# Global attention in a four-part layer kernel: column sums of every second block on VectorE, and a new planned order

## The chip, the cores and the metric

The kernel runs on one core of one Trainium2 chip. The metric is the device time of one execution in microseconds (us). The kernel before takes 2231.05 us, the median of three runs (2231.03, 2231.05 and 2246.01).

## What is computed

The input is 16 sequences of 256 tokens with 128 features. The reference adds two parallel branches to the normalised input, twice. Cut to what matters here:

```
x  = L0_attn_x                                       # (16, 256, 128)
xn = layernorm(x)
x  = x + mamba(xn) + experts(xn)                     # selective scan; 8 experts, top 1
xn = layernorm(x)
x  = x + global_attention(xn) + local_layers(xn)     # local_layers: two layers of window attention and gated MLP

# global_attention, 16 heads of 8 features, per sequence:
q, k    = l2norm(q), l2norm(k)
g       = arccos(clip(q @ k.T, -1 + 1e-7, 1 - 1e-7))
score   = (1 + g) ** (-3.2)
n_r     = sum(score, axis=-1);  n_c = sum(score, axis=-2)
k_tilde = score / n_r[:, None] / n_c[None, :]
probs   = k_tilde / max(sum(k_tilde, -1), 1e-12)
out     = probs @ v
```

The change concerns `n_c`, the sum over the queries for each key, and the power that makes `score`.

## The kernel before

The sequences are worked in 8 pairs of 512 tokens. Each pair passes through four kinds of work: the selective scan (units named `m_...`, VectorE's 128x1024 products and scans), the experts (`e_...`, 46 weight tiles that are loaded by routing), the global attention (`g_...`) and two local layers (`shift`, `qkv`, ... `down`). Units of several pairs and kinds run interleaved, so that each engine finds work while another unit waits.

**The order.** The order on each engine is not written by hand. `all_units` (L157) makes a list of 3,290 units with a due time and their predecessors; `durations` (L127) and the table `STAGES` (L59) give the time of each stage on its engine; `LANDS` is the time after a stage until its result can be used; `LATER` and `STREAM` are offsets on the due times by kind of unit and by stream; `SWITCH` is the price put on ScalarE for changing its activation table; `CLOCK` divides the matmul times. `schedule` (L394) plays the engines forward: whenever an engine is free it takes, among the stages that are ready, the one with the earliest due time. The five engine programs are then written out in this order, with semaphores between them. Each engine works through its own list strictly in turn.

**The global attention.** A block is 4 heads of one sequence; there are 8 blocks for a pair and 64 in all. Within a block, keys lie on the 128 partitions (two key tiles, `kt`) and the 256 queries in the free dimension, so one block is a tile of 128x2048. The steps of a block are `g_score` (TensorE at L1063, clipping on VectorE at L1607), `g_ln` (two logarithms on ScalarE, L1351 and L1353), `g_sub` (GpSimd, L1823), `g_tan` (tanh and arctangent, L1359 and L1362), `g_pow` (ScalarE: a logarithm at L1369, then eight exponentials at L1374), `g_av` (VectorE: a reciprocal at L1616 and two products at L1619 that scale the values; then TensorE at L1077) and `g_ev`, `g_avT`. The eight exponentials are one for each head and key tile, 128x256 each, because each also leaves the sum of its 256 results in one column of `vt`: these are the column sums `n_c`. Two buffers alternate (`la[m % 2]`, `vt[m % 2]`), so that block m + 2 starts its logarithm only when block m has passed TensorE's L1077.

Of the kernel before, what the change touches and what calls it, by code (L numbers as in the profile page):

```python
# [6 lines left out]
ALU = mybir.AluOpType  # L7
ACT = mybir.ActivationFunctionType
AX = mybir.AxisListType

P = 128
SEQS, L, DM = 16, 256, 128
# [22 lines left out]
GH, GD = 16, 8  # L35
HB = 4
# [35 lines left out]
    "g_ev": [("ACT", 0.6)], "g_avT": [("PE", 0.44), ("DVE", 1.05)], "g_oT": [("PE", 0.44), ("ACT", 0.6)],  # L72
    "g_out": [("PE", 0.89), ("DVE", 0.68)], "out": [("DVE", 0.69), ("SP", 0.1)], "zeros": [("DVE", 0.34)],
    "shift": [("PE", 0.22), ("ACT", 0.97)], "norm": [("DVE", 0.17), ("ACT", 0.5)], "qn": [("DVE", 1.22)], "heads": [("PE", 0.88), ("ACT", 1.03)],
    "score": [("PE", 1.0), ("DVE", 0.61)], "pt": [("PE", 2.32), ("ACT", 0.7)], "pv": [("PE", 0.64)], "on": [("DVE", 0.78)],
    "oT": [("PE", 0.44), ("ACT", 0.6)], "wo": [("PE", 1.83), ("DVE", 0.42)], "ln": [("PE", 0.69), ("DVE", 0.77), ("ACT", 0.54)],
    "ln2": [("DVE", 0.72)], "lnT": [("PE", 0.22), ("DVE", 0.54)], "up": [("PE", 0.86)], "gelu": [("ACT", 1.2)],
    "hid": [("DVE", 0.48)], "down": [("PE", 1.34), ("DVE", 0.42)],
}

LANDS = {"PE": 0.27, "ACT": 0.12, "DVE": 0.12, "SP": 4.5, "POOL": 0.15}
LOAD_TIME = 1.29
CLOCK = 0.88

DUAL = ("m_du", "m_bx", "m_scan", "m_hc", "m_fin", "qn", "g_hd")
POOLED = ("g_sub", "qkv")

NEEDS = {"e_ln": "ln", "e_route": "ln", "m_weights": "ln", "m_dt": "ln", "m_ex": "ln", "f_ln": "ln", "g_norm": "ln", "g_ln": "ln", "g_pow": "ln",
         "norm": "ln", "pt": "ln", "ln": "ln", "m_in": "silu", "g_tan": "tan", "gelu": "gelu"}
SWITCH = 127.0  # L90

LATER = {"down": 9, "e_down": 27, "e_lg": -177, "e_ln": 421, "e_load": -1379, "e_place": 30, "e_pre": -533, "e_route": -824,
         "e_scat": 827, "e_store": -1322, "e_tr": 261, "e_up": 40, "e_xn": -205, "e_xt": -160, "f_ln": 337, "f_tr": -1175,
         "f_xn": 125, "f_yg": 758, "g_av": 86, "g_avT": -766, "g_ev": -1332, "g_hd": -30, "g_ln": 728, "g_norm": -329, "g_oT":
         355, "g_out": 176, "g_pow": 587, "g_qkv": 73, "g_score": 51, "g_sq": 85, "g_sub": 1181, "g_tan": 60, "gelu": -398,
         "heads": 45, "hid": -32, "l_weights": 124, "ln": -103, "ln2": 5, "lnT": -6, "m_B": 636, "m_C": -449, "m_bx": 56,
         "m_dt": 27, "m_du": -6, "m_ex": -11, "m_fin": 286, "m_hc": 82, "m_in": -32, "m_load": 285, "m_out": -1531, "m_scan":
         1342, "m_sum": 17, "m_turn": -313, "m_weights": -862, "m_xp": 1631, "norm": -9, "oT": -3, "on": -102, "out": 152,
         "pt": -29, "pv": 73, "qkv": 47, "qn": -92, "score": -1, "shift": -37, "up": -72, "wo": 32, "x_load": 78, "zeros": 451}

STREAM = {("e", 0): 131, ("e", 1): 87, ("e", 2): 61, ("e", 3): 65, ("e", 4): 580, ("e", 5): 193, ("e", 6): 235,
# [13 lines left out]

LOADED = [15.0, 24.0]

# [9 lines left out]
def durations(unit):  # L127
    u, n, b, k = unit
    if u == "e_xt" and n >= GJ[1]:
        return [("PE", 0.11), ("DVE", 0.22)]  # L130
    if u == "e_up" and n >= GJ[1]:
        return [("PE", 0.89), ("DVE", 0.82)]
    if u == "m_in":
        return [("PE", 0.86), ("ACT", 0.62)] if k % 2 else [("PE", 0.86), ("DVE", 3.15), ("ACT", 0.62)]
    if u == "e_scat":
        return [("POOL", 1.5 * TT * (GP[n + 1] - GP[n]))]
    if u == "qkv":
        return [("PE", 0.86), ("ACT", 0.6)] if k % 3 else [("PE", 1.72), ("ACT", 1.02), ("DVE", 3.6), ("POOL", 2.36)]
    return STAGES[u]
# [4 lines left out]


def stages(unit):
    return [(e, time / CLOCK if e == "PE" else time) for e, time in durations(unit)]


def stream(unit):  # L150
# [396 lines left out]
def build(nc, d, out):  # L547
    ctx = ExitStack()
    with ctx:
# [9 lines left out]
        t, a, v, g, s = nc.tensor, nc.scalar, nc.vector, nc.gpsimd, nc.sync  # L559
# [90 lines left out]
        vt = [sb(f"vt{k}", [P, 2, HB, 32])[:] for k in range(2)]  # L650
# [38 lines left out]
        la = [a1.get(HB, 512) for _ in range(2)]  # L689
# [7 lines left out]
        oT, oo, hid, ga, hn, h2T = [], [], [], [], [], []  # L697
# [14 lines left out]
        for x_, y_ in ((a0, a0), (a2, a3)):  # L712
            q = len(wE)
# [14 lines left out]
        for q in range(2):  # L728
# [11 lines left out]
            for x_, y_ in ((seg, d["segment"]), (stp, d["steps"])):  # L740
# [15 lines left out]
        v_own, a_own = sem("v_own"), sem("a_own")  # L756
        nv, na = Tally(), Tally()
# [19 lines left out]
        p_gs, v_gs, a_ln, g_sub, a_at, v_vt, p_av, a_av = (sem("p_gs"), sem("v_gs"), sem("a_ln"), sem("g_sub"), sem("a_at"), sem("v_vt"),  # L777
                                                        sem("p_av"), sem("a_av"))
# [453 lines left out]
        def scalar_program():  # L1232
            for u, i, b, k in order(plan, "ACT"):
                unit = (u, i, b, k)
                n = i
                l = i % LAY
# [22 lines left out]
                elif u == "e_xt":  # L1259
                    a.wait_ge(p_xt, i + 1)  # L1260
                    q = tile_group(i)
# [3 lines left out]
                elif u == "e_up":  # L1265
                    a.wait_ge(p_h, i + 1)
                    q = tile_group(i)
# [33 lines left out]
                elif u == "m_ex":  # L1301
                    q, c = divmod(k, CH)
# [8 lines left out]
                    for j in range(NG):  # L1311
                        e = a.activation(dA[k % 2][:, j].rearrange("p (s l) -> p s l", s=2)[:, :, 1:],  # L1312
                                         dtv[:, c].rearrange("p (s l) -> p s l", s=2)[:, :, 1:], ACT.Exp,
                                         scale=a_neg[:, c, q * NG + j:q * NG + j + 1])
# [49 lines left out]
                elif u == "g_pow":  # L1364
# [3 lines left out]
                    a.wait_ge(a_own, arctan_done[m])  # L1368
                    a.activation(at, at, ACT.Ln, bias=one_b[:, 1:2], scale=-2.0).then_inc(a_own, na.up())  # L1369
                    a.wait_ge(a_own, na.n)  # L1370
                    for hi in range(HB):
                        for kt in range(2):
                            part = at[:, hi, kt * L:(kt + 1) * L]
                            e = a.activation(part, part, ACT.Exp, scale=-3.2, accum_out=vt[m % 2][:, kt, hi, GD + 2:GD + 3])  # L1374
                    e.then_inc(a_at, 1)
                elif u == "g_ev":
                    m = BLOCKS // 2 * i + 2 * b + k
# [67 lines left out]
        def vector_program():  # L1445
            for u, i, b, k in order(plan, "DVE"):
# [162 lines left out]
                elif u == "g_av":  # L1609
# [3 lines left out]
                    if m >= 2:  # L1613
                        v.wait_ge(p_av, m - 1)
                    w = vt[m % 2]
                    v.reciprocal(w[:, :, :, GD], w[:, :, :, GD + 2]).then_inc(v_own, nv.up())  # L1616
                    v.wait_ge(v_own, nv.n)
                    for kt in range(2):
# [385 lines left out]
```

## Time and profile of the kernel before

| | |
|---|---|
| median of three runs | 2231.05 us |
| the profiled execution, its own time | 2229.43 us |
| span of the profiled execution, first to last instruction | 2227.9 us |
| TensorE matmul busy | 1918.6 us (86%) |
| VectorE busy | 1749.3 us (79%) |
| ScalarE busy | 1716.7 us (77%) |
| GpSimd busy | 606.3 us (27%) |
| mean granted TensorE clock | 0.892 of full |

Busy time is the time in which at least one instruction of that engine ran. No single engine fills the span. The first 250 us hold the routing, the first scans and the first experts. From 250 to 1900 us all kinds of work run side by side. After 1900 us the scans have ended, and the last pairs' attention and local layers remain.

### The profile page before, as it was taken

To read this page: it belongs to the slowest core of one execution; us is meant where nothing else is said; L and a number is where in the kernel's file an instruction comes from. 1 tells how busy PE (TensorE), PEld (TensorE's weight loads), DVE (VectorE), ACT (ScalarE), POOL (GpSimd) and SP (SyncE) were. 2 spreads that over 40 slices of the span, in tenths; PEclk is the share of its full clock that TensorE was granted. 3 is DMA by queue.
4 is the path that set the end of the run, shared out by engine and by line. 5 is a ranking of instruction groups with operands and counts; after the bars stand their busy time and mean duration, and the time that the engine had idled before them with its cause. 6 is when DMAs were issued, how large, how long until landed. Compare 5 with 4: busy or idle time off the path is not lost.

```text
span 2227.9 us, 37707 instructions
## 1 busy us (share of the span) xinstructions
PE 1918.6 (86%) x13746; PEld 1454.8 (65%) x13746; DVE 1749.3 (79%) x2649; ACT 1716.7 (77%) x2817; POOL 606.3 (27%) x272
## 2 busy tenths in 40 slices
PE   3677988989897889898889987899789989899997
PEld 2564766778575667667666666667666767676776
DVE  4889897675899889869976799779987898856553
ACT  2446787838887478897888989887888787897987
POOL 2351222222231033421242223403233132313221
PEclk9788888999998988999888998999889998898989
DMA  7651112442111111011200121011100111000000
GB/s 238 223 181 54 48 57 72 131 144 69 59 63 48 49 44 57 30 40 48 67 17 4 49 62 53 11 53 39 62 11 11 62 54 48 1 1 6 1 1 6
DMA packets 67687, 126.74 MB, mean 57 GB/s; under 512 B 8852, under 2 KB 40276, under 8 KB 67380
## 3 DMA queue, kind: packets, MB, share of 16 engines
q1 hardware_dynamic: 61808, 113.19, 16.2%
q0 software_dynamic: 2816, 7.21, 0.9%
q10 hardware_dynamic: 2884, 3.93, 0.5%
q8 instruction: 114, 1.87, 0.4%
q14 instruction: 65, 0.53, 0.1%
HBM read 111.46 MB, written 12.85 MB: 56 GB/s over the span
## 4 chain that ended last, share of the span: by engine, by line
PE 39%; DVE 25%; issue 17%; ACT 14%; DMA 2%; SPq 2%; POOL 0%; DVEq 0%; another core or an unknown queue 0%; ACTq 0%; POOLq 0%
PE ps L815 6%; DVE hB L1536 5%; PE ps L1063 4%; PE ps L1123 3%; DVE hB L1530 3%; PE ps L1159 2%; DVE hB L1542 2%; PE ps L1195 2%; ACT L810 2%; PE ps L1013 2%; PE ps L1166 2%; PE ps L1165 2%; DVE lss L1659 2%; DVE rb L1666 2%; ACT arena L1374 2%
## 5 line engine op out<-in xcount | busy, mean ns | idle before, releaser
L1823 POOL TENSOR_TENSOR arena<-arena 128x1024 f32<-128x1024 f32 x128 | 345.8, 2724 | 755.9 <-ACT arena L1353 755.8
L1827 POOL TENSOR_TENSOR arena<-arena,rb 128x1024 f32<-128x1024 f32 x64 | 166.2, 2596 | 672.0 <-DVE rb L1666 672.0
L1536 DVE TENSOR_TENSOR_SCAN hB<-dA,hB 128x1024 f32<-128x1024 f32 x128 | 316.7, 2479 | 0.7 <-ACT dA L1312 0.5
L815 PE MATMUL ps<-w_ident,arena 128*128 128x128 f32 x879 | 158.4, 333 | 104.9 <-DVE arena L1469 30.7
L815 PEld LDWEIGHTS ps<-w_ident,arena 128*128 128x128 f32 x879 | 127.5, 173 | 136.3 <-issue 81.2
L1374 ACT ACTIVATE arena<-arena 128x256 f32<-128x256 f32 x512 | 205.4, 402 | 2.0
L1312 ACT ACTIVATE dA<-mv,w_A_log 128x510 f32<-128x510 f32 x256 | 168.5, 712 | 49.3 <-DVE hB L1536 48.6
L1123 PE MATMUL ps<-w_l_wqkv,arena 128*128 128x512 f32 x384 | 196.3, 640 | 10.5 <-DVE nmx L1684 6.2
L810 ACT ACT_TABLE_LOAD x147 | 188.6, 1283 | 15.3 <-issue 12.7
L1530 DVE TENSOR_TENSOR hB<-BC,mv 128x1024 f32<-128x1024 f32 x128 | 189.3, 1483 | 13.8 <-PE ps L1013 10.8
L1607 DVE TENSOR_SCALAR arena<-ps 128x1024 f32<-128x1024 f32 x128 | 155.2, 1217 | 40.6 <-PE ps L1063 40.5
L1542 DVE TENSOR_TENSOR hB<-hB,BC 128x1024 f32<-128x1024 f32 x128 | 186.5, 1458 | 0.4
L1013 PE MATMUL ps<-w_ident,hB 128*128 128x128 f32 x1024 | 153.2, 298 | 34.5 <-DVE hB L1542 33.2
L1063 PE MATMUL ps<-gqT,gkT 8*128 8x256 f32 x1024 | 160.6, 460 | 21.6 <-issue 4.2
L1351 ACT ACTIVATE arena<-arena,one_b 128x2048 f32<-128x2048 f32 x64 | 127.9, 1999 | 64.3 <-DVE arena L1607 59.8
L1013 PEld LDWEIGHTS ps<-w_ident,hB 128*128 128x128 f32 x1024 | 129.6, 156 | 53.6 <-DVE hB L1542 43.9
L1426 ACT ACTIVATE PT<-ps 128x640 f32<-128x640 f32 x128 | 89.1, 696 | 73.7 <-PE ps L1166 55.8
L1684 DVE TENSOR_REDUCE nmx<-ps 128x4 f32<-128x512 f32 x128 | 87.5, 684 | 69.9 <-PE ps L1147 69.7
L1166 PE MATMUL ps<-ident_q,nmx 128*128 128x192 f32 x512 | 132.3, 341 | 0.0
L1063 PEld LDWEIGHTS ps<-gqT,gkT 8*128 8x128 f32 x1024 | 97.4, 212 | 51.3 <-issue 34.9
L1353 ACT ACTIVATE arena<-arena,one_b 128x2048 f32<-128x2048 f32 x64 | 128.2, 2003 | 2.1
L1369 ACT ACTIVATE arena<-arena,one_b 128x2048 f32<-128x2048 f32 x64 | 127.7, 1995 | 0.1
(222 smaller groups left out, 4554.6 us busy)
## 6 DMA issues: line engine op xcount, KB each, us to landing
BC<-bc_d SPq DMA_DIRECT2D x128, 512.0 KB
BC<-in_experts SPq DMA_DIRECT2D x16, 514.0 KB
arena<-in_experts SPq DMA_DIRECT2D x15, 514.0 KB
mv<-in_experts SPq DMA_DIRECT2D x15, 514.0 KB, 3.6
arena<-in_x SPq DMA_DIRECT2D x8, 256.0 KB, 5.6
xnT_d<-arena SPq DMA_DIRECT2D x8, 256.0 KB, 4.9
hB<-xnT_d SPq DMA_DIRECT2D x8, 256.0 KB
x<-in_x SPq DMA_DIRECT2D x8, 256.0 KB, 4.0
```

What stands on the lines that cost most here:

```text
L810: a.preload_act_table_set(names[0])
L815: return t.transpose(out_, in_, ident[0:k, 0:k])
L1013: e = t.matmul(lb()[:, tt * P:(tt + 1) * P], hB[k % 2][:, j, tt * P:(tt + 1) * P], ident, is_transpose=True, start=q == j == tt == 0, stop ...
L1063: e = t.matmul(lb(z)[:, kt * L:(kt + 1) * L], gkT[32 * hi:32 * hi + GD, hb, kt * P:(kt + 1) * P], gqT[32 * hi:32 * hi + GD, hb], start=Tru ...
L1123: e = t.matmul(lb(z), hT1[b][:, tt * P:(tt + 1) * P], w_lqkv[:, l, (w + z) * INNER:(w + z + 1) * INNER], start=True, stop=True)
L1166: e = t.matmul(lb(z)[:, P:SC], top[1], ident_q[:], start=False, stop=True)
L1312: e = a.activation(dA[k % 2][:, j].rearrange("p (s l) -> p s l", s=2)[:, :, 1:], dtv[:, c].rearrange("p (s l) -> p s l", s=2)[:, :, 1:], A ...
L1374: e = a.activation(part, part, ACT.Exp, scale=-3.2, accum_out=vt[m % 2][:, kt, hi, GD + 2:GD + 3])
L1530: v.tensor_tensor(hB[k % 2], Bb[q % 2], bc(du[:, c:c + 1], [P, NG, T]), ALU.mult).then_inc(v_bx, 1)
L1536: v.tensor_tensor_scan(hf, flat2(dA[k % 2]), hf, 0.0, ALU.mult, ALU.add).then_inc(v_scan, 1)
L1542: v.tensor_tensor(hB[k % 2], hB[k % 2], Cb[q % 2], ALU.mult).then_inc(v_hc, 1)
L1823: g.tensor_tensor(la[m % 2][:, half], la[m % 2][:, half], cl[m % 2][:, half], ALU.subtract).then_inc(g_sub, 1)
```

## The change

In the blocks with odd index within their sequence (k = 1 and 3 of 0 to 3; 32 of the 64 blocks), ScalarE makes the power in one exponential of 128x2048 that leaves no sums. VectorE makes the eight sums of the block in one `tensor_reduce` ahead of its reciprocal. The other 32 blocks keep the eight exponentials. The tables of the planner change with it: `g_pow` of an odd block is set to 3.96 us instead of 5.34 on ScalarE, `g_av` to 2.82 instead of 0.53 on VectorE; VectorE's `score`, and its share of `e_xt` and `e_up` for the second group of experts, are set longer; results on ScalarE and VectorE land later by 0.09 and 0.08 us, and the same time is taken off the stage (`OVERLAP`); the price of changing the activation table goes from 127 to 147; all the offsets in `LATER` and `STREAM` are new. So the order on each engine is another one.

```
-    "score": [("PE", 1.0), ("DVE", 0.61)], ...
+    "score": [("PE", 1.0), ("DVE", 0.68)], ...
...
-LANDS = {"PE": 0.27, "ACT": 0.12, "DVE": 0.12, "SP": 4.5, "POOL": 0.15}
+LANDS = {"PE": 0.27, "ACT": 0.21, "DVE": 0.2, "SP": 4.5, "POOL": 0.15}
 LOAD_TIME = 1.29
 CLOCK = 0.88
+OVERLAP = {"ACT": 0.09, "DVE": 0.08}
...
-SWITCH = 127.0
+SWITCH = 147.0
-LATER = {"down": 9, "e_down": 27, "e_lg": -177, ...
+LATER = {"down": 23, "e_down": 18, "e_lg": -138, ...
-STREAM = {("e", 0): 131, ("e", 1): 87, ...
+STREAM = {("e", 0): 81, ("e", 1): 58, ...
...
     if u == "e_xt" and n >= GJ[1]:
-        return [("PE", 0.11), ("DVE", 0.22)]
+        return [("PE", 0.11), ("DVE", 0.28)]
     if u == "e_up" and n >= GJ[1]:
-        return [("PE", 0.89), ("DVE", 0.82)]
+        return [("PE", 0.89), ("DVE", 1.12)]
...
+    if u == "g_pow" and k % 2:
+        return [("ACT", 3.96)]
+    if u == "g_av" and k % 2:
+        return [("DVE", 2.82), ("PE", 1.0)]
...
 def stages(unit):
-    return [(e, time / CLOCK if e == "PE" else time) for e, time in durations(unit)]
+    return [(e, time / CLOCK if e == "PE" else time - OVERLAP.get(e, 0.0)) for e, time in durations(unit)]
...
                     a.wait_ge(a_own, na.n)
-                    for hi in range(HB):
-                        for kt in range(2):
-                            part = at[:, hi, kt * L:(kt + 1) * L]
-                            e = a.activation(part, part, ACT.Exp, scale=-3.2, accum_out=vt[m % 2][:, kt, hi, GD + 2:GD + 3])
+                    if k % 2:
+                        e = a.activation(at, at, ACT.Exp, scale=-3.2)
+                    else:
+                        for hi in range(HB):
+                            for kt in range(2):
+                                part = at[:, hi, kt * L:(kt + 1) * L]
+                                e = a.activation(part, part, ACT.Exp, scale=-3.2, accum_out=vt[m % 2][:, kt, hi, GD + 2:GD + 3])
                     e.then_inc(a_at, 1)
...
                     w = vt[m % 2]
+                    if k % 2:
+                        v.tensor_reduce(w[:, :, :, GD + 2].rearrange("p y h -> p h y"), la[m % 2].rearrange("p h (y q) -> p h y q", y=2), AX.X,
+                                        ALU.add).then_inc(v_own, nv.up())
+                        v.wait_ge(v_own, nv.n)
                     v.reciprocal(w[:, :, :, GD], w[:, :, :, GD + 2]).then_inc(v_own, nv.up())
```

## Rows read from the trace of the kernel before

**Rows 1.** The page's busy line, and span with mean granted clock of the core.

```profile
PE 1918.6 (86%) x13746; PEld 1454.8 (65%) x13746; DVE 1749.3 (79%) x2649; ACT 1716.7 (77%) x2817; POOL 606.3 (27%) x272
core 0: 2227.9 us, clock 0.892
```

**Rows 2.** Busy time by three stretches: stretch, length, busy us, clock, DMA, GB/s.

```profile
0.00:250.00 250.00, 165.50 (x921) 124.96 (x921) 191.85 (x328) 112.69 (x219) 86.89 (x64) 0.83 0.50 159
250.00:1900.00 1650.00, 1455.23 (x10579) 1104.07 (x10571) 1372.20 (x1978) 1326.37 (x2145) 435.69 (x173) 0.90 0.17 52
1900.00:2228.00 328.00, 297.87 (x2256) 225.80 (x2254) 185.22 (x344) 277.68 (x454) 83.75 (x35) 0.90 0.01 3
```

**Rows 3.** The chain that ended last: shares by engine, then by line.

```profile
PE 39%; DVE 25%; issue 17%; ACT 14%; DMA 2%; SPq 2%; POOL 0%; DVEq 0%; another core or an unknown queue 0%; ACTq 0%; POOLq 0%
PE ps L815 6%; DVE hB L1536 5%; PE ps L1063 4%; PE ps L1123 3%; DVE hB L1530 3%; PE ps L1159 2%; DVE hB L1542 2%; PE ps L1195 2%; ACT L810 2%; PE ps L1013 2%; PE ps L1166 2%; PE ps L1165 2%; DVE lss L1659 2%; DVE rb L1666 2%; ACT arena L1374 2%
```

**Rows 4.** Same busy columns, five stretches of 100 us.

```profile
300.00:400.00 100.00, 80.78 (x533) 61.74 (x533) 81.30 (x116) 75.91 (x126) 29.03 (x12) 0.79 0.20 60
600.00:700.00 100.00, 85.83 (x629) 65.15 (x628) 96.54 (x94) 83.94 (x130) 30.05 (x13) 0.90 0.19 61
1300.00:1400.00 100.00, 84.85 (x651) 64.55 (x649) 94.70 (x108) 90.12 (x145) 31.13 (x11) 0.88 0.17 53
1700.00:1800.00 100.00, 93.32 (x679) 69.06 (x679) 76.84 (x128) 75.06 (x126) 16.28 (x7) 0.95 0.13 41
2000.00:2100.00 100.00, 94.61 (x702) 70.36 (x701) 54.43 (x96) 82.66 (x130) 28.57 (x12) 0.91 0.01 4
```

**Rows 5.** The eight exponentials, by stretch: busy ScalarE, instructions (16 a block).

```profile
250.00:1900.00 1650.00, 168.52 (x816) 0.90 0.17 52
1900.00:2228.00 328.00, 42.92 (x208) 0.90 0.01 3
```

**Rows 6.** One block's eight exponentials in the chain: start, us, what.

```profile
1991.22 3.30 ACT arena L1374 x16
```

**Rows 7.** Groups by line: busy us, mean ns, idle before; ScalarE's 128x2048 and 128x256.

```profile
L1374 ACT ACTIVATE arena<-arena 128x256 f32<-128x256 f32 x512 | 205.4, 402 | 2.0
L1362 ACT ACTIVATE arena<-arena 128x2048 f32<-128x2048 f32 x64 | 122.3, 1911 | 2.0
```

**Rows 8.** Groups by line: VectorE's sums and maxima over the free dimension.

```profile
L1659 DVE TENSOR_REDUCE lss<-arena 128x16 f32<-128x1024 f32 x64 | 77.5, 1210 | 47.2 <-ACT arena L1400 47.2
L1684 DVE TENSOR_REDUCE nmx<-ps 128x4 f32<-128x512 f32 x128 | 87.5, 684 | 69.9 <-PE ps L1147 69.7
```

**Rows 9.** One line each: duration ns min/median/max, first and last start.

```profile
L1659 DVE TENSOR_REDUCE lss<-arena x64: 1187/1210/1223, 179.4 to 2153.6; 128x16 f32<-128x1024 f32 x64
L1530 DVE TENSOR_TENSOR hB<-BC,mv x128: 1198/1218/7798, 62.2 to 1914.3; 128x1024 f32<-128x1024 f32 x128
```

**Rows 10.** Waits around the scaled values: total us, times, longest us.

```profile
DVE vt L1616 <- ACT arena L1374: 15.6, 7, 5.3
PE ps L1077 <- DVE vt L1619: 5.0, 4, 3.2
PE ps L1077 <- ACT arena L1374: 1.9, 1, 1.9
```

**Rows 11.** TensorE's longest waits after 250 us, same columns.

```profile
PE ps L1013 <- DVE hB L1542: 23.9, 21, 3.1
PE ps L815 <- DVE arena L1676: 22.7, 10, 4.7
PE ps L815 <- DVE arena L1698: 18.5, 11, 4.1
...
PE ps L1140 <- ACT PT L1426: 6.7, 2, 4.0
```

**Rows 12.** Groups by line: VectorE's part of the second experts' `e_up` (four each).

```profile
L1490 DVE TENSOR_SCALAR hB<-ps,BC 128x128 f32<-128x128 f32 x64 | 17.8, 343 | 6.9 <-PE ps L972 6.9
L1490 DVE TENSOR_SCALAR hB<-ps,mv 128x128 f32<-128x128 f32 x60 | 16.6, 343 | 2.6 <-PE ps L972 2.6
```

More of the change, by code:

```diff
@@ L74 @@
     "shift": [("PE", 0.22), ("ACT", 0.97)], "norm": [("DVE", 0.17), ("ACT", 0.5)], "qn": [("DVE", 1.22)], "heads": [("PE", 0.88), ("ACT", 1.03)],
-    "score": [("PE", 1.0), ("DVE", 0.61)], "pt": [("PE", 2.32), ("ACT", 0.7)], "pv": [("PE", 0.64)], "on": [("DVE", 0.78)],
+    "score": [("PE", 1.0), ("DVE", 0.68)], "pt": [("PE", 2.32), ("ACT", 0.7)], "pv": [("PE", 0.64)], "on": [("DVE", 0.78)],
     "oT": [("PE", 0.44), ("ACT", 0.6)], "wo": [("PE", 1.83), ("DVE", 0.42)], "ln": [("PE", 0.69), ("DVE", 0.77), ("ACT", 0.54)],
@@ L89 @@
          "norm": "ln", "pt": "ln", "ln": "ln", "m_in": "silu", "g_tan": "tan", "gelu": "gelu"}
-SWITCH = 127.0
[L92 to L99, printed above, removed]
@@ L101 @@
-STREAM = {("e", 0): 131, ("e", 1): 87, ("e", 2): 61, ("e", 3): 65, ("e", 4): 580, ("e", 5): 193, ("e", 6): 235,
[13 rows of a table removed]
+SWITCH = 147.0
+LATER = {"down": 23, "e_down": 18, "e_lg": -138, "e_ln": 844, "e_load": -1811, "e_place": -9, "e_pre": -636, "e_route": -1015,
+         "e_scat": 811, "e_store": -1442, "e_tr": 433, "e_up": 41, "e_xn": 133, "e_xt": -129, "f_ln": 559, "f_tr": -794,
+         "f_xn": 181, "f_yg": 1126, "g_av": 92, "g_avT": -1157, "g_ev": -1665, "g_hd": -31, "g_ln": 1515, "g_norm": -139,
+         "g_oT": 464, "g_out": 401, "g_pow": 402, "g_qkv": 87, "g_score": 50, "g_sq": 5, "g_sub": 1473, "g_tan": 62, "gelu":
+         -244, "heads": 104, "hid": 105, "l_weights": 402, "ln": -502, "ln2": 102, "lnT": -9, "m_B": 1191, "m_C": -904, "m_bx":
+         718, "m_dt": -26, "m_du": -87, "m_ex": 0, "m_fin": 127, "m_hc": 108, "m_in": -46, "m_load": 478, "m_out": -1132,
+         "m_scan": 1562, "m_sum": 2, "m_turn": -849, "m_weights": -358, "m_xp": 1524, "norm": -19, "oT": -2, "on": -56, "out":
+         407, "pt": -21, "pv": 100, "qkv": 38, "qn": -39, "score": 0, "shift": -80, "up": -390, "wo": 9, "x_load": 548,
+         "zeros": 670}
@@ L116 @@
+STREAM = {("e", 0): 81, ("e", 1): 58, ("e", 2): 88, ("e", 3): 122, ("e", 4): 636, ("e", 5): 194, ("e", 6): 217,
[13 rows of a table added]
 LOADED = [15.0, 24.0]
```

26 rows, old and new, of the table STREAM are left out of this document.

## The prediction

> **What bounds the kernel now.** I read the busy line first. TensorE is busy 86% of the span, VectorE 79%, ScalarE 77% [rows 1]: three engines are loaded nearly alike, and none fills the time. The stretches tell more. From 250 to 1900 us VectorE is busy for 1372.2 of 1650 us (83%) and ScalarE for 1326.4 (80%); after 1900 us VectorE falls to 185.2 of 328 (56%) while ScalarE rises to 277.7 (85%) [rows 2]. In single stretches of 100 us VectorE is at 95 to 97%, the bound of that stretch [rows 4]. Third, the chain of work that ended last: TensorE holds 39% of it, VectorE 25%, ScalarE 14%, issue 17% [rows 3]. So of VectorE's 1749.3 busy us some 557 (25% of 2227.9) lie on the path, a share of 0.32 (557 / 1749.3). The eight exponentials hold 2% of the chain [rows 3], 44.6 us, of the 211.4 us that their line is busy [rows 5]: a share of 0.21. Last, the waits: after 250 us TensorE's three longest are all behind VectorE, 23.9, 22.7 and 18.5 us; the longest behind ScalarE is 6.7 [rows 11]. The reader should see that time added to VectorE is paid more often than time taken from ScalarE is earned.
>
> **The change part by part.** All sums are made against the profiled execution, 2229.43 us (span 2227.9 and 1.5 around it); the median of the runs is 2231.05, 1.6 above it.
>
> *ScalarE.* Eight exponentials of a block take 3.30 us from first start to last end, sums included [rows 6]. An activation of 128x2048 from and to the same tile takes 1.91 [rows 7]. Saved: 1.39 us x 32 blocks = 44.5 us of ScalarE. At the path share of that line, 0.21, this is worth 44.5 x 0.21 = -9 us. Bounds: 0 if other work always covers it, -44.5 if all of it is on the path.
>
> *VectorE.* A reduction of 128x2048 to 128x8 does not occur before. The nearest rows are 128x1024 to 128x16 at 1.210 us and 128x512 to 128x4 at 0.684, the latter from PSUM [rows 8]. Their slope is (1.210 - 0.684) / 512, so 1.027 ns a column; 1024 columns more give 2.26 us. Two of the 1.210 would be 2.42. I take 2.3, near the slope, since one instruction has its start once. Added: 2.3 x 32 = 73.6 us of VectorE. At VectorE's path share of 0.32 this costs +23 us. Bounds: 0, if all lies in idle time, and +73.6. The reduction itself should not be stretched by GpSimd: the 128x1024 one stays between 1.187 and 1.223 us in all 64, while the product with two inputs at L1530 reaches 7.798 [rows 9].
>
> *The block's own path.* From the start of the exponentials to the scaled values it is longer by 2.3 - 1.39 = 0.91 us. Who waits? VectorE's queue already stood behind the exponentials 7 times for 15.6 us; these waits shorten, and the saved time goes into the reduction. TensorE's L1077 waited 4 times for the scaled values and once for the exponentials, 5 of 64 blocks [rows 10]. Half of these, 2.5, times 0.91 is +2 us. In all other blocks TensorE comes later than the values, since other units stand before it in its list; if that cover were gone it would be 32 x 0.91 = +29 us, the upper bound. What queues behind the reduction on VectorE is whatever unit the list has next, and that cost is the +23 above. The wait of the reciprocal for the sums holds VectorE for the end of one instruction only; I put it inside the 2.3. No DMA is added, removed or tied to another wait; SP and GpSimd get new places for their old instructions.
>
> *The order.* This has no row, since every engine's list is drawn anew. What can be read is how wrong the old tables were. `score` was planned at 0.61 us on VectorE and takes 0.684 [rows 8]: 128 x 0.074 = 9.5 us not foreseen. The second experts' `e_up` was planned at 0.82; the line takes 17.8 + 16.6 = 34.4 us for 31 units, 1.11 each [rows 12]: 9.0 us. So 18.5 us of VectorE work stood in the old plan as nothing, and the new tables have it. Against this, a new draw can be worse where the plan and the chip differ. I bound the gain by TensorE's three longest waits behind VectorE, 23.9 + 22.7 + 18.5 = 65 us [rows 11], and the loss by half of that, 33. I take a gain of a little under half, -30, because the corrected times are VectorE's and these waits are behind VectorE. It is the weakest term.
>
> Sum: -9 + 23 + 2 - 30 = -14 us, so 2229.4 - 14 = 2215 for an execution like the profiled one, and 2217 against the median.
>
> One rule speaks against the change. First the row: VectorE is at 79%, ScalarE at 77%, and between 250 and 1900 us 83% and 80% [rows 1, 2], so the change moves work to the busier of the two, 2.3 us added for 1.39 saved. The Trainium skill (Perfetto Trace Analysis, section Optimizing Scalar/DVE Operations) says that work which both engines can do should rather move to ScalarE when VectorE is saturated. By that rule the sum would be the first rival's; by the rows above VectorE is saturated only in stretches.
>
> **The rivals.**
>
> *VectorE becomes the bound (slower).* Place: 250 to 1900 us, where 816 / 16 = 51 blocks lie [rows 5], half of them odd, 25.5. With every reduction there on the path: 25.5 x 2.3 = 59 us, and the remaining 6.5 blocks at 0.32 add 5, so 64 instead of 23. With the other terms kept: -9 + 64 + 2 - 30 = +27, 2258 us. It decides from the point where more than half of the added 73.6 us lies on the path: 73.6 x s = 9 + 30 - 2 gives s = 0.50. For it: the stretches at 95 to 97% [rows 4], and VectorE's place in TensorE's waits [rows 11]. Against it: the share now is 0.32, blocks can be planned into stretches such as 1700 to 1800 us, with VectorE at 77% [rows 4], and after 1900 us it has 143 us idle.
>
> *The order gives back more (faster by over 1%).* The draw gains 50 of the possible 65 us, and with fewer gaps TensorE's granted clock rises. The mean is 0.892 [rows 1] of the two levels 1.2 and 2.4 GHz, so (1 - 0.892) x 2 = 21.6% of the span, 481 us, ran at 1.2. Where TensorE was busy 81% of a stretch the clock was 0.79, where 93% it was 0.95 [rows 4]. The Trainium skill (TensorE: Matmul & The Clock Gate, section What's actually happening) says that the slow clock is the default and that activity releases it; these rows point the same way, though the stretch at 94.6% has 0.91. One hundredth more of mean clock moves 44.6 us from the lower to the higher level; at 86% busy that halves 38 us, saving 19 us of TensorE, and at TensorE's path share (39% x 2227.9 / 1918.6 = 0.45) 9 us of span. Then -9 + 23 + 2 - 50 - 9 = -43: 2188 us. For it: 18.5 us of corrected times, and 225 us in which TensorE is idle after 250 us (1978 - 1455.2 - 297.9) [rows 2]. Against it: the order before was drawn by the same procedure, and errors of 18.5 in 2228 us are small.
>
> *Nothing moves.* Other units cover both engines' terms, as they cover 59 of 64 blocks now, and the new order is worth the same as the old: 2231 us.
>
> **How the numbers follow.** Chances: forecast 0.35, order gives back more 0.33, VectorE the bound 0.20, nothing moves 0.12. About 1%, 22 us, is what a measurement here can tell from no change: the limits are 2209 and 2253. The forecast's own range, with the order term between -50 and -10, is 2197 to 2237; about a tenth of its chance falls below 2209. Faster by over 1%: 0.33 + 0.03 = 0.36. Slower: 0.20. Within: 0.44. The range reaches from 10 us below the second rival, 2178, to just above the first, 2260; outside lie the order's full 65 us with a better clock still, and a bound VectorE with no gain from the order (2258 + 30 = 2288).
>
> **What would show it.** L1374 should appear 256 times with its reading of sums, and a new 128x2048 exponential 32 times at 1.9 us; ScalarE's busy time should fall by about 44 us. A reduction 128x8 from 128x2048 should appear 32 times at 2.26 to 2.42 us with hardly any spread, and VectorE's busy time should rise by about 74. TensorE's L1077 should wait for `vt` no more than some 10 us in total. If the order term is right, TensorE's waits behind VectorE after 250 us are shorter though VectorE is busier. The prediction is wrong toward slower if VectorE's share of the chain rises above a third with its stretches at 95% becoming longer, and toward faster if the mean granted clock rises above 0.90.

## The result, and the profile after

The changed kernel takes 2285.72 us (median of four runs, 2269.82 to 2296.21) against 2231.04 for the kernel before: a ratio of 1.0228, with a 95% interval of 1.0162 to 1.0295. It is slower by 2.3%, about 51 us by the ratio. The forecast was 2217, and the range ended at 2260.

The busy line and the core's line of the changed kernel, answering to [rows 1]; this execution took 2296.21 us:

```profile
PE 1955.2 (85%) x13746; PEld 1471.9 (64%) x13746; DVE 1846.1 (80%) x2681; ACT 1695.3 (74%) x2350; POOL 595.7 (26%) x272
core 0: 2294.9 us, clock 0.881
```

This execution is 67 us longer than the profiled one of the kernel before. TensorE runs the same 13,746 matmuls, yet is busy 37 us longer, at a lower mean clock; the other 30 us are added idle time of TensorE. ScalarE is busy 21 us less, not 44: its table loads went from 147 to 160, which is 17 us. VectorE is busy 97 us more, 73 of them the reductions; the other 24 lie in instructions that the change left as they were.

The three stretches, answering to [rows 2]:

```profile
0.00:250.00 250.00, 161.94 (x923) 124.53 (x924) 196.61 (x330) 108.38 (x219) 82.45 (x64) 0.84 0.50 161
250.00:1900.00 1650.00, 1434.56 (x10240) 1074.00 (x10238) 1409.55 (x1958) 1289.42 (x1730) 422.84 (x172) 0.89 0.16 51
1900.00:2295.00 395.00, 358.73 (x2588) 273.34 (x2587) 239.93 (x395) 297.49 (x402) 90.39 (x37) 0.87 0.01 4
```

By 1900 us TensorE has done 337 matmuls fewer than before had (923 + 10240 against 921 + 10579), and it finishes them in the last stretch at a mean clock of 0.87, where before had 0.90. At the rate of before's last stretch, 2256 in 328 us, 337 matmuls are about 49 us: most of the 67 is lost by 1900 us, and the rest in the last stretch.

The groups of the changed instructions, answering to [rows 7, 8], and the table loads:

```profile
L1378 ACT ACTIVATE arena<-arena 128x2048 f32<-128x2048 f32 x32 | 61.1, 1911 | 1.0
L1626 DVE TENSOR_REDUCE vt<-arena 128x8 f32<-128x2048 f32 x32 | 73.0, 2280 | 6.9 <-ACT arena L1378 6.9
...
L816 ACT ACT_TABLE_LOAD x160 | 205.3, 1283 | 15.0 <-issue 12.2
```

Each instruction costs what the forecast put on it: 1.91 and 2.28 us. What went wrong lies in what the time is worth, not in how long it is.

The chain's shares by engine, answering to [rows 3]:

```profile
PE 43%; DVE 27%; issue 16%; ACT 10%; DMA 3%; SPq 2%; POOL 0%; DVEq 0%; ACTq 0%; POOLq 0%
```

VectorE went from 25 to 27%, short of the third that was to show it as the bound. From this page alone the 51 us cannot be told apart.

### The profile page after: what moved, and what is told of

It reads as the page before. It is cut to its first block, busy times and chain, and to the rows that moved or that the text cites. A ratio compares the mean times of both kernels' runs of the same rounds, so it can differ in the third digit from the quotient of the medians.

```text
span 2294.9 us, 37272 instructions
## 1 busy us (share of the span) xinstructions
PE 1955.2 (85%) x13746; PEld 1471.9 (64%) x13746; DVE 1846.1 (80%) x2681; ACT 1695.3 (74%) x2350; POOL 595.7 (26%) x272
## 4 chain that ended last, share of the span: by engine, by line
PE 43%; DVE 27%; issue 16%; ACT 10%; DMA 3%; SPq 2%; POOL 0%; DVEq 0%; ACTq 0%; POOLq 0%
DVE hB L1545 6%; PE ps L821 5%; PE ps L1069 4%; PE ps L1129 3%; PE ps L1165 3%; DVE hB L1539 3%; DVE hB L1551 3%; PE ps L1019 2%; PE ps L1201 2%; PE ps L1172 2%; PE ps L1171 2%; DVE rb L1679 2%; DVE lss L1672 2%; PE ps L1083 2%; PE ps L1185 1%
## 5 line engine op out<-in xcount | busy, mean ns | idle before, releaser
L1840 POOL TENSOR_TENSOR arena<-arena,rb 128x1024 f32<-128x1024 f32 x64 | 157.2, 2457 | 894.0 <-DVE rb L1679 894.0
L1545 DVE TENSOR_TENSOR_SCAN hB<-dA,hB 128x1024 f32<-128x1024 f32 x128 | 322.9, 2529 | 0.6
L1539 DVE TENSOR_TENSOR hB<-BC,mv 128x1024 f32<-128x1024 f32 x128 | 179.7, 1411 | 20.9 <-PE ps L1019 20.7
L1551 DVE TENSOR_TENSOR hB<-hB,BC 128x1024 f32<-128x1024 f32 x128 | 181.9, 1425 | 0.3
L1019 PE MATMUL ps<-w_ident,hB 128*128 128x128 f32 x1024 | 147.7, 292 | 30.2 <-DVE hB L1551 29.4
L1357 ACT ACTIVATE arena<-arena,one_b 128x2048 f32<-128x2048 f32 x64 | 127.9, 1999 | 31.8 <-DVE arena L1616 21.9
L1359 ACT ACTIVATE arena<-arena,one_b 128x2048 f32<-128x2048 f32 x64 | 128.2, 2003 | 2.1
L1129 PEld LDWEIGHTS ps<-w_l_wqkv,arena 128*128 128x128 f32 x384 | 70.5, 200 | 92.2 <-issue 76.5
L1165 PEld LDWEIGHTS ps<-arena 64*128 64x128 f32 x1536 | 105.0, 203 | 37.5 <-issue 37.1
```

The lines of the kernel that those rows point to most:

```text
L1019: e = t.matmul(lb()[:, tt * P:(tt + 1) * P], hB[k % 2][:, j, tt * P:(tt + 1) * P], ident, is_transpose=True, start=q == j == tt == 0, stop ...
L1129: e = t.matmul(lb(z), hT1[b][:, tt * P:(tt + 1) * P], w_lqkv[:, l, (w + z) * INNER:(w + z + 1) * INNER], start=True, stop=True)
L1165: t.matmul(lb(z)[:, cols], kT[head_rows(z), k, b * L + kt * P:b * L + (kt + 1) * P], qT[head_rows(z), k, at:at + cols.stop - cols.start], ...
L1539: v.tensor_tensor(hB[k % 2], Bb[q % 2], bc(du[:, c:c + 1], [P, NG, T]), ALU.mult).then_inc(v_bx, 1)
L1545: v.tensor_tensor_scan(hf, flat2(dA[k % 2]), hf, 0.0, ALU.mult, ALU.add).then_inc(v_scan, 1)
L1551: v.tensor_tensor(hB[k % 2], hB[k % 2], Cb[q % 2], ALU.mult).then_inc(v_hc, 1)
```

## Experiments: the instructions and the order, one at a time

The first four runs cross the two halves of the change. All deltas below are the ratio to the kernel before on the same chip, times 2231 us.

**The instructions in the old order.** Edit to the kernel before: only the two program parts of the change, none of its tables.

```
+                    if k % 2:
+                        e = a.activation(at, at, ACT.Exp, scale=-3.2)
+                    else:
...
+                    if k % 2:
+                        v.tensor_reduce(w[:, :, :, GD + 2].rearrange("p y h -> p h y"), la[m % 2].rearrange("p h (y q) -> p h y q", y=2), AX.X,
+                                        ALU.add).then_inc(v_own, nv.up())
+                        v.wait_ge(v_own, nv.n)
                     v.reciprocal(w[:, :, :, GD], w[:, :, :, GD + 2]).then_inc(v_own, nv.up())
```

> The order and all tables of the kernel before, with the change's instructions alone: in the 32 odd blocks one exponential of 128x2048 and one reduction of 128x2048. Two theories of the 55 us (2231 to 2286). Load theory: VectorE is the bound, and most of the 55 us comes from the 73 us of reductions wherever they are put; this kernel should take 2265 to 2300 us. Order theory: the instructions cost what the forecast's terms say, -9 + 23 + 2 = +16 us, and the rest is the new order; this kernel should take 2240 to 2255 us.

Measured: 2301.91 us, ratio 1.0301 (1.0276 to 1.0327), +67 us. The order theory's 2240 to 2255 was missed by far; the load theory's 2265 to 2300 is passed by 2 us.

**The new order with the old instructions.** Edit to the changed kernel: all tables kept, both program parts taken back.

> All tables and so the whole order of the changed kernel, but every block keeps its eight exponentials with sums and has no reduction. Load theory: without the reductions the time falls back to 2225 to 2245 us. Order theory: the new order is slow by itself; 2260 to 2285 us, at most some 20 us below the changed kernel.

Measured: 2289.4 us, ratio 1.0259 (1.0234 to 1.0283), +58 us. The order theory's range ended 4 us lower, and the load theory's 2245 is far off. So each half alone is as slow as the whole. Neither theory holds by itself: the old order cannot carry the new instructions, and the new order is slow without them.

**The exponential alone, in the old order.** Edit to the kernel before:

```
-                g.memset(vt[k][:, :, :, GD + 1:GD + 2], 1.0).then_inc(g_set, 1)
+                g.memset(vt[k][:, :, :, GD + 1:GD + 3], 1.0).then_inc(g_set, 1)
...
+                    if k % 2:
+                        e = a.activation(at, at, ACT.Exp, scale=-3.2)
+                    else:
...
```

> The order of the kernel before; in the 32 odd blocks one exponential of 128x2048 and no reduction, so that the column sums of these blocks are left out (a column of ones stands in for them). ScalarE has 44 us less work and VectorE no more. Forecast's term: -9 us, 2222 us. If ScalarE's time is on the path as often as its busy share, -44 x 0.77 = -34 us, 2197. If other work always covers it, 2231.

Measured: 2233.96 us, ratio 1.0003 (0.9989 to 1.0018). ScalarE's busy time, the fourth entry, fell by 42 us against [rows 1]:

```profile
PE 1915.3 (86%) x13746; PEld 1457.5 (65%) x13746; DVE 1748.5 (78%) x2649; ACT 1674.7 (75%) x2337; POOL 608.7 (27%) x272
```

The time did not follow, though the exponentials held 2% of the chain. The chain's shares moved by one point (ScalarE 14 to 13%, VectorE 25 to 26%); that other work of the same length took its place fits this, but was not followed step by step.

**The reduction alone, in the old order.** Edit to the kernel before:

```
+                    if k % 2:
+                        v.tensor_reduce(w[:, :, :, GD + 2].rearrange("p y h -> p h y"), la[m % 2].rearrange("p h (y q) -> p h y q", y=2), AX.X,
+                                        ALU.add).then_inc(v_own, nv.up())
+                        v.wait_ge(v_own, nv.n)
                     v.reciprocal(w[:, :, :, GD], w[:, :, :, GD + 2]).then_inc(v_own, nv.up())
```

> The order of the kernel before; all blocks keep their eight exponentials with sums, and in the 32 odd blocks VectorE makes the same sums once more in one reduction of 128x2048. VectorE has 73 us more work and ScalarE no less. Forecast's term: +23 us and +2 to +7 for the longer path of the block, 2256 to 2262 us. Load theory: +50 to +75 us, 2281 to 2306. If covered: 2231.

Measured: 2309.83 us, ratio 1.0351 (1.0326 to 1.0376), +78 us for 73 us of work. The forecast's price was 23, and the load theory's range is passed by 4 us.

```profile
L1618 DVE TENSOR_REDUCE vt<-arena 128x8 f32<-128x2048 f32 x32 | 72.8, 2276 | 6.5 <-ACT arena L1375 6.4
```

As the order is the same, one place can be laid beside itself. VectorE in the kernel before, 2122 to 2126 us (start, us, line and operation, idle before it):

```profile
2122.99 0.25 DVE L1712 BATCH_NORM_AGGREGATE lst<-lst 128x2 f32<-128x6 f32 x2
2123.16 0.17 DVE L1616 RECIPROCAL vt<-vt 128x8 f32<-128x8 f32 x1
2123.36 0.29 DVE L1619 TENSOR_TENSOR vt<-gv,vt 128x32 f32<-128x32 f32 x2
2123.84 0.73 DVE L1718 TENSOR_SCALAR arena<-ps,lst,lrstd 128x128 f32<-128x128 f32 x2 [0.18 <-ACT lrstd L1436]
```

The same place with the reduction:

```profile
2193.38 0.25 DVE L1717 BATCH_NORM_AGGREGATE lst<-lst 128x2 f32<-128x6 f32 x2
2193.55 2.26 DVE L1618 TENSOR_REDUCE vt<-arena 128x8 f32<-128x2048 f32 x1
2195.84 0.21 DVE L1621 RECIPROCAL vt<-vt 128x8 f32<-128x8 f32 x1
2196.08 0.29 DVE L1624 TENSOR_TENSOR vt<-gv,vt 128x32 f32<-128x32 f32 x2
```

In the last 128 us of the kernel before VectorE is busy for only 59.6, but not idle at the moment that counts: it comes to the reciprocal straight from other work, with no idle time to put 2.26 us into. Worked out from the start times of both traces, VectorE was idle ahead of the reciprocal in only 3 of the 32 odd blocks in the kernel before. TensorE behind it, before:

```profile
2122.36 1.09 PE L815 MATMUL ps<-w_ident,arena 128*128 128x128 f32 x8
2123.76 1.07 PE L1077 MATMUL ps<-arena,vt 128*32 128x256 f32 x16 [0.31 <-issue]
2124.76 0.44 PE L815 MATMUL ps<-w_ident,arena 128*128 128x128 f32 x2
2125.13 1.13 PE L1063 MATMUL ps<-gqT,gkT 8*128 8x256 f32 x8
```

and with the reduction:

```profile
2192.74 1.09 PE L816 MATMUL ps<-w_ident,arena 128*128 128x128 f32 x8
2196.47 1.07 PE L1078 MATMUL ps<-arena,vt 128*32 128x256 f32 x16 [2.64 <-issue]
2197.47 0.44 PE L816 MATMUL ps<-w_ident,arena 128*128 128x128 f32 x2
2197.84 2.07 PE L1064 MATMUL ps<-gqT,gkT 8*128 8x256 f32 x8
```

The wait before the block's product grew from 0.31 to 2.64 us, and the eight matmuls behind it at L1064 take 2.07 instead of 1.13. It is put down to "issue", but in both kernels the product starts 0.1 us after the scaled values are done (2123.65 and 2196.37 us), so it is a wait for VectorE. The clock goes with the slow matmuls. The two stretches around this place with the reduction, and the second of them in the kernel before (columns as in [rows 2]):

```profile
2193.00:2197.00 4.00, 1.36 (x20) 1.04 (x22) 3.90 (x10) 2.33 (x4) 0.00 (x0) 1.00 0.00 0
2197.00:2203.00 6.00, 6.00 (x32) 4.14 (x25) 2.65 (x8) 5.35 (x4) 0.80 (x1) 0.57 0.01 3
```

```profile
2126.00:2132.00 6.00, 6.00 (x51) 4.39 (x48) 2.92 (x8) 5.94 (x6) 1.88 (x1) 1.00 0.01 3
```

TensorE worked 1.36 of 4 us, and the next 6 us ran at a mean of 0.57, so for most of the time at 1.2 GHz of the two levels 1.2 and 2.4. In the kernel before the same work ran at 1.00. So a wait is paid twice here: VectorE's 2.26 us, and then slower matmuls. The lag against the kernel before grows from 70 us ahead of this place to 76 at 2150 us (times of the kernel before). The busy line shows the same of the whole run:

```profile
PE 1951.5 (85%) x13746; PEld 1481.5 (64%) x13746; DVE 1818.1 (79%) x2681; ACT 1719.5 (75%) x2817; POOL 611.7 (27%) x272
```

The span, 2306.6 us, is 79 longer than before's: TensorE is busy 33 us longer for the same matmuls, and idle 46 us longer. The waits of TensorE ahead of the block's product, in all after 250 us (total us, times, longest), put down to "issue": first before, then with the reduction.

```profile
PE ps L1077 <- issue: 6.5, 7, 1.5
```

```profile
PE ps L1078 <- issue: 44.0, 21, 4.2
```

In each of these places the product starts within 0.3 us of the end of the scaled values: they come late in 21 places for 44.0 us, where 6.5 us were lost before.

## Experiments: where an added microsecond is paid

**The new order with the lightest load.** Edit to the changed kernel: the reduction is taken out, the single exponential stays.

> The order of the changed kernel with the lightest load: in the odd blocks one exponential, and no reduction, so that the column sums of these blocks are left out (a column of ones stands in). ScalarE has 44 us and VectorE 73 us less than the heavier version of each. Order theory: the new order is slow whatever the odd blocks cost, 2275 to 2290 us. If the reductions are still paid in the new order: 2210 to 2240.

Measured: 2262.08 us, ratio 1.0113 (1.0054 to 1.0171), +25 us. It lies between the two expectations. This is what the order is worth with everything taken off that can be: still 25 us behind the old order with its heavier load. Against it, the reductions in the new order cost 51 - 25 = 26 us of 73, and the eight exponentials 58 - 25 = 33 us of 44. By the intervals of the ratios the 26 can be off by 20 us and the 33 by 14. So the new order, which was made for the reductions, hides a part of them, two thirds by the medians; it hides little of ScalarE's.

**More work on ScalarE, in the old order.** Edit to the kernel before:

```
+                    if k % 2:
+                        e.then_inc(a_own, na.up())
+                        a.wait_ge(a_own, na.n)
+                        e = a.activation(at, at, ACT.Copy)
                     e.then_inc(a_at, 1)
```

> The order of the kernel before; every block keeps its eight exponentials, and in the 32 odd blocks ScalarE copies the tile of 128x2048 onto itself once more before it reports the block done: about 2.1 us more on ScalarE and on the block's path, 67 us in all. If only VectorE is tight (load theory): 2231 to 2250 us. If a fixed order is tight on each engine, so that what is added anywhere ahead of a wait is paid almost in full: 2280 to 2300.

Measured: 2268.74 us, ratio 1.0166 (1.0097 to 1.0235), +37 us for 61 us of copies and their waits:

```profile
L1379 ACT ACTIVATE arena<-arena 128x2048 f32<-128x2048 f32 x32 | 61.2, 1912 | 1.0
```

Neither range was met, but the same engine that gave nothing back for 42 us taken away charges some 0.6 for each added microsecond (0.35 to 0.86 by the interval). The chain's shares:

```profile
PE 36%; ACT 26%; DVE 18%; issue 15%; DMA 3%; SPq 1%; POOL 0%; DVEq 0%; ACTq 0%; POOLq 0%
```

ScalarE went from 14% [rows 3] to 26% with 61 us more. So a share of the chain is no property of an engine that a small change leaves alone. This fits several chains of nearly the same length beside each other, of which the share shows the one that ended last by little; the other chains themselves were not traced.

**Half the reduction.** Edit to the run with the reduction alone: only one key tile.

```
-                        v.tensor_reduce(w[:, :, :, GD + 2].rearrange("p y h -> p h y"), la[m % 2].rearrange("p h (y q) -> p h y q", y=2), AX.X,
-                                        ALU.add).then_inc(v_own, nv.up())
+                        v.tensor_reduce(w[:, 0, :, GD + 2], la[m % 2][:, :, 0:L], AX.X, ALU.add).then_inc(v_own, nv.up())
```

> The order of the kernel before; as the run with the reduction alone, but the reduction takes in one key tile only, 128x1024, about 1.2 us, 39 us in all. If added VectorE time is paid one for one from the first microsecond: 2268 to 2276 us. If there is a cushion that the full reduction overran: below 2250.

Measured: 2274.93 us, ratio 1.0181 (1.0126 to 1.0237), +40 us for 39:

```profile
L1618 DVE TENSOR_REDUCE vt<-arena 128x4 f32<-128x1024 f32 x32 | 38.7, 1208 | 8.2 <-ACT arena L1375 8.2
```

The first range was met. Half the work costs half the time, about one for one (0.7 to 1.4 by the interval); no cushion shows.

**The reduction after the values.** Edit to the run with the reduction alone: it stands behind the two products, so that TensorE is free to go on, and ScalarE waits for it before it writes the buffer anew (the lines are those against the kernel before).

```
                     e.then_inc(v_vt, 1)
+                    if k % 2:
+                        v.tensor_reduce(spare[:].rearrange("p (h y) -> p h y", y=2), la[m % 2].rearrange("p h (y q) -> p h y q", y=2), AX.X,
+                                        ALU.add).then_inc(v_own, nv.up())
+                        reduced[m] = nv.n
...
                         a.wait_ge(v_vt, m - 1)
+                        if m - 2 in reduced:
+                            a.wait_ge(v_own, reduced[m - 2])
```

> The order of the kernel before; as the run with the reduction alone, but VectorE makes the 128x2048 reduction after it has reported the scaled values, into a tile that nobody reads, so that TensorE's product of the block does not wait for it, only what stands behind it in VectorE's list does. If the 77 us come from VectorE's list: 2290 to 2310 us. If they come from the longer path of the block: 2231 to 2250.

Measured: 2279.75 us, ratio 1.0189 (1.0135 to 1.0242), +42 us. It lies between: of the 78 us, 42 remain when VectorE's list and the next use of the buffer stand behind the reduction, and 36 (give or take 13 by the intervals) came from the block's own path. TensorE's waits put down to "issue" ahead of the product, here L1079, fall from 44.0 to 8.5 us.

## Experiments: why the new order is slow

The forecast gave the order -30 us because the new tables are nearer to the trace. They are: VectorE in the kernel before, 1309 to 1315 us, back to back:

```profile
1309.07 1.22 DVE L1530 TENSOR_TENSOR hB<-BC,mv 128x1024 f32<-128x1024 f32 x1 [0.32 <-PE ps L1013]
1310.21 1.22 DVE L1542 TENSOR_TENSOR hB<-hB,BC 128x1024 f32<-128x1024 f32 x1
1311.35 1.22 DVE L1607 TENSOR_SCALAR arena<-ps 128x1024 f32<-128x1024 f32 x1
1312.48 2.28 DVE L1536 TENSOR_TENSOR_SCAN hB<-dA,hB 128x1024 f32<-128x1024 f32 x1
```

Each lasts 1.22 us, but they start 1.14, 1.14 and 1.13 apart. (The Trainium skill, Perfetto Trace Analysis, section Optimizing Scalar/DVE Operations, says that the end of an instruction, its write acknowledgement, overlaps with the next one; these rows agree, with 0.08 us.) The old table held such a stage for 1.22, the new one for 1.22 - 0.08 = 1.14. With 1,580 stages on VectorE and 1,081 on ScalarE in the planner's list, `OVERLAP` takes 126 and 97 us of planned time away, while the corrections that I counted add 18.5. In effect the old tables held a margin, and the change removed it. Even so the plan promised little: played by its own tables, `schedule` ends at 2232.9 us for the kernel before and at 2224.5 for the changed one, 8 us less and not 30.

To test it, I drew orders myself for the changed kernel's instructions: same start (the offsets of the kernel before), the same random search, 585,000 trials each, two seeds with the margin (`OVERLAP` at 0, old `LANDS`) and two without. The other tables are those of the change, except `SWITCH`, which stays at 127 in all of them.

```
 with margin:                               without:
 LANDS = {..."ACT": 0.12, "DVE": 0.12...}    LANDS = {..."ACT": 0.21, "DVE": 0.2...}
 OVERLAP = {"ACT": 0.0, "DVE": 0.0}          OVERLAP = {"ACT": 0.09, "DVE": 0.08}
 LATER, STREAM: searched                    LATER, STREAM: searched
```

> The changed kernel's instructions, with an order drawn by us: the planner's tables as in the change, but without OVERLAP and with the old LANDS, so that each stage on ScalarE and VectorE is held 0.08 to 0.09 us longer (a margin); the offsets come from a search of 585,000 trials from the offsets of the kernel before. Margin theory (the new order is slower than hoped because the change took the margin out of the tables, so that a plan tuned on them has no slack for what the planner does not see): the two orders with margin come out no slower than the two without, 2260 to 2295 us, though the planner holds them to be the longer ones. Draw theory (an order's time is a lottery around the plan, margin or not): the two without margin come out faster.

> As the run before, a second search with margin from another seed. Margin theory: 2270 to 2305 us. Draw theory: slower than the two without margin.

> As the two runs before, same start and the same number of trials, but with the tables of the change (OVERLAP and new LANDS: no margin). Margin theory: 2290 to 2330 us, as slow as the orders with margin or slower. Draw theory: 2245 to 2275 us, since the planner holds it shorter than those with margin.

> As the run before, a second search without margin from another seed. Margin theory: 2290 to 2330 us. Draw theory: 2245 to 2275 us.

| | us | ratio to before | 95% interval |
|---|---|---|---|
| with margin, 1 | 2271.2 | 1.0170 | 1.0145 to 1.0195 |
| with margin, 2 | 2270.83 | 1.0148 | 1.0119 to 1.0178 |
| without, 1 | 2341.3 | 1.0467 | 1.0433 to 1.0500 |
| without, 2 | 2339.77 | 1.0479 | 1.0454 to 1.0505 |

The orders with margin are 70 us faster, though the planner, each by its own tables, ranks them the other way round (2278 and 2295 us with, 2253 and 2252 without). Those with margin lie in their ranges; those without are some 10 us above the margin theory's range and 65 above the draw theory's. The busy time by engine from 250 to 1900 us, of the first with margin and then of the first without:

```profile
250.00:1900.00 1650.00, 1443.56 (x10395) 1077.16 (x10391) 1424.58 (x1981) 1295.68 (x1751) 428.41 (x173) 0.90 0.17 52
```

```profile
250.00:1900.00 1650.00, 1422.61 (x10041) 1060.99 (x10038) 1372.00 (x1920) 1277.34 (x1713) 427.16 (x170) 0.88 0.16 50
```

With margin TensorE does 354 more matmuls in this stretch, in more busy time and at a higher clock.

What does the margin make up for? TensorE's matmuls are planned at 0.88 of full clock in both. Two more draws had no margin on ScalarE and VectorE, but 6% on TensorE (some 410,000 trials each).

```
-CLOCK = 0.88
+CLOCK = 0.83
```

> The changed kernel's instructions and its tables without margin on ScalarE and VectorE, but TensorE's stages planned longer (CLOCK 0.83 instead of 0.88, so 6% more); an order searched from the offsets of the kernel before, here with 406,000 trials. If the margin on ScalarE and VectorE helped only because TensorE really takes longer than planned, 2255 to 2290 us, like the two draws with margin. If the margin is needed on ScalarE and VectorE themselves, 2310 to 2350, like the two draws without.

> As the run before, from another seed, 413,000 trials: 2255 to 2295 us if time missing on TensorE is what the margin makes up for, 2310 to 2360 if not.

Measured: 2309.41 us (ratio 1.0334, 1.0305 to 1.0362) and 2293.28 (1.0257, 1.0226 to 1.0287). They lie between the two groups: the first outside both of its ranges, by less than 1 us from the upper one, the second inside the range for a margin that makes up for TensorE's time, near its end. By the medians a longer TensorE makes up for 31 to 47 of the 70 us, with fewer trials; whether the rest needs margin on the two other engines, two draws 16 us apart do not show.

The planner can also be played with the order on every engine held as a kernel has it, so that only the tables differ. With the change's stage times and the margin it ends at 2305 us for the old order (the first run: 2302), 2307 for the changed kernel (2286), 2278 and 2295 for the draws with margin (both 2271), and 2337 and 2338 for those without (2341 and 2340). That is within 24 us of each. Without the margin it puts all six between 2225 and 2253, which is 23 to 88 us too short. So the tables without margin are too short as a whole, though a single stage comes nearer to the trace by them, and the searches by them took orders that the chip runs slowly. This is the planner's arithmetic and no run; it puts the two draws with `CLOCK` at 0.83 at 2342 and 2376, 32 and 83 us too long.

Which waits the margin stands for stays open. A rival also stays: all searches began at the offsets of the kernel before, whose tables hold the margin, and the two without it ended farther from that order (of TensorE's 1,732 stages, 12,900 and 15,987 pairs stand the other way round, against 11,256 and 9,962). Distance alone does not give the time: the first draw with `CLOCK` at 0.83 has 12,812 and is 32 us faster than the one with 12,900. How much of the change's own +25 us is missing margin is not shown by a run either: its offsets were searched elsewhere, and better than mine without margin (2286 against 2340). None of these orders beats the kernel before.

## Why the prediction was wrong, point by point

**ScalarE, -9 us.** The price of the instructions was right (1.39 us a block). Worth: nothing in the old order, some 33 us (give or take 14) in the new one. The path share of 0.21 from the chain described neither.

**VectorE, +23 us.** The reduction was sized right (2.28 us; 2.3 forecast), and it shows no spread worth naming. In the new order its cost is 26 us of 73 (give or take 20), near the forecast's share of 0.32; this may be chance, as the same share failed threefold in the old order, where 73 us cost 78. The forecast was made from the old order's chain, where the price was one for one.

**The block's path, +2 us.** The step counted past waits: TensorE had waited 5 times in 64, so I called the other blocks covered. In the example above TensorE stood 0.31 us waiting already, so there was no cover; the wait is put down to "issue", a releaser that I left out of the count, with 6.5 us in 7 waits in all. With the reduction in the old order the path cost 36 us. In the new order TensorE waits ahead of the same product, now L1083, for 20 us in all. That is twice the 10 that I had named as the sign, but by this count, with "issue", the kernel before already had 11.5; the waits put down to `vt` alone are 5.0 us in both:

```profile
PE ps L1083 <- issue: 14.8, 10, 5.7
...
PE ps L1083 <- DVE vt L1632: 5.0, 5, 1.8
```

**The order, -30 us.** This is the step that failed most. The order alone, with the old instructions, measured +58; order and exponentials together were forecast at -39 and measured at +25. The sign that I named for this term failed too: summed over all rows, TensorE's waits behind VectorE after 250 us are 156 us against 143 before. I argued that corrected durations make a better order. They made a plan that was too short: I counted the 18.5 us that the new tables add and overlooked the 223 us that `OVERLAP` takes out, though it stood in the diff. The bound on the loss, +33, was half of a gain, and rested on no row.

**The rival that VectorE becomes the bound** named the side and not the mechanism: half of the loss is there without a single reduction, and VectorE's share of the chain rose from 25 to 27% only. The signs that I set for slower, a share above a third and longer stretches at 95%, did not come: of the 100 us stretches three are above 94% before, and three after. Its condition, half of the added time on the path, was by the medians not met in the new order (26 / 73). The rule that the prediction set beside it, that with a saturated VectorE it may make sense to move work to ScalarE (the Trainium skill, Perfetto Trace Analysis, section Optimizing Scalar/DVE Operations), points the right way in the old order: an added microsecond cost 1.07 on VectorE (78 / 73) and 0.6 on ScalarE (37 / 61).

**The clock** moves with the time, as the second rival had it, the other way round. The four runs of the changed kernel go from 2269.82 us at a mean clock of 0.895 to 2296.21 at 0.881: 19 us for one hundredth, where I had worked out 9. These runs show that the two go together and not which leads; the example of the reduction shows one wait leading to slow matmuls. The Trainium skill (TensorE: Matmul & The Clock Gate, section What's actually happening) has the slow clock as the default that activity releases; that example agrees, with TensorE busy 1.36 of 4 us ahead of the stretch at 0.57.

## What to carry to other kernels

In a kernel whose engines each follow a fixed list, an engine's share of the chain is not the price of a microsecond on it: adding 73 us to VectorE cost 78, adding 61 to ScalarE cost 37, and taking 42 from ScalarE gave nothing. Ask of each place whether its engine is idle just there, and measure instructions and order apart before believing either. And tables whose single stages fit a trace can still be too short as a whole: here draws with 0.08 to 0.09 us more on each stage were 70 us faster on the chip. Before a new order is believed, the planner can be played with the old order held and the new stage times, and with the new order held and the old margin: with the margin it puts both at over 2300 us, where the search had promised 2224.5.

## What the runs showed that I had not expected

One late matmul can cost more than its lateness: behind 2.64 us of waiting, eight matmuls took 2.07 us instead of 1.13, at a mean clock of 0.57. And two changes that are each slower alone by 67 and 58 us are slower by 51 together.
